# Hand-written engine orders throughout, the running-maximum rows as a bias column, VectorE's cast of a hidden chunk one chunk earlier, and a ring of six hidden chunks, in an fp32r decoder layer

### What does this kernel compute?

```python
# attention
qk = einsum('bthd,bshd->bhts', x @ Wq.T, x @ Wk.T * D**-0.5)      # H=16, D=8
attn = softmax(where(causal, qk, -inf)); qkv = einsum('bsdh,bhts->bthd', v, attn)
return (layernorm(qkv) * gamma + beta) @ Wo.T
# context attention
scores = einsum('bqd,bkd->bqk', q @ Wq.T + bq, ctx @ Wk.T) * E**-0.5
return softmax(scores) @ (ctx @ Wv.T + bv) @ Wo.T + bo
# feed-forward, F=512, 8 experts
gates = entmax_bisect(xt @ Wr + br); gates = where(gates > 1e-9, gates, 0)
h = relu(einsum('td,edf->etf', xt, W1) + b1[:, None, :])
out = einsum('etd,te->td', einsum('etf,efd->etd', h, W2) + b2[:, None, :], gates)
# the layer
x = x + attn(layernorm(x)); x = x + xattn(ctx, layernorm(x)); x = x + ffn(layernorm(x))
```

### Which lines change?

- HB goes from 4 to 6. To make room, h_hi and h_lo now lie over prob, and ones_bf and max_rows are gone.
- VectorE's step F1 (h_hi of an even chunk, then h_lo) is split into FH (h_hi) and F1 (h_lo); FH of an even chunk stands one chunk earlier, ahead of h_lo of the odd chunk before it.
- The fourth matmul of the K parts is gone. Its rows come as a column max_col, loaded by a DMA of 128 single elements on ScalarE's queue, and are added as the bias of part_hi on ScalarE; VectorE's scalar for the low rows becomes lo_k, LO_K + max_col, made once (lok.0).
- All lists are written out, with moves: seven casts of w1 and w2 instead of eleven stand ahead of T.1 on ScalarE; GpSimd makes the low parts in another order, three of them (w1.4, w2.5, w2.7) after R.2. TensorE's list has 86 fillers instead of 81; among them, in the hidden chunks, F2.8 has 14 instead of 13, and F2.12, F1.24, F1.27 and F1.40 have one each instead of none. Functions for making low parts of weights on VectorE are added, and no list calls them.

```diff
...
-HB = 4
+HB = 6
 
 
 PE_ORDER = """
-T.0@w QK.0@y+3 QK.6@s QK.3@m QK.1@t QK.4@w QK.2@y QK.5@m QK.7@s+1 V.0@y MAX.2@t+2 T.1@m+1 MAX.3@s MAX.5@w
+T.0@w QK.0@y+3 QK.3@m QK.6@s+1 QK.1@t QK.2@y QK.4@w QK.5@m+1 QK.7@s+1 MAX.2@t V.0@y+1 T.1@m+1 MAX.3@s MAX.5@w
 MAX.1@t MAX.0@s+1 MAX.4@w+1 kp.0@t+3 gwo.0@y+4 vp.0@s MT.0@w+2 QK.11@m QK.9@y QK.15@w QK.12@m QK.14@y QK.8@t
-QK.10@s QK.13@w V.1@m SC.0@t SC.1@w MAX.11@s MAX.10@t SC.2@w MAX.6@s MAX.9@t SC.3@w+1 MAX.7@s SC.4@t PV.0@m
-MAX.8@w SC.5@s SC.6@t ka.0@m SC.7@w MT.1@s PV.1@t vo.0@y+1 BT.0@t BT.1@m SC.8@w SC.9@s SC.10@t SC.11@w SC.12@s
-T.2@m SC.13@t SC.14@w WO.0@m PV.2@T+1 SC.15@w+1 T.4@S+1 PV.3@s XS.0@T BT.3@W BT.2@w PT.0@S+1 XO.0@m+4 T.3@s+3
-WO.1@T+5 XT.0@w+1 T.6@t LG.0@S+5 F1.0@m F1.1@t T.5@S F1.2@y F1.3@w F1.4@m XS.1@s+2 F2.0@T+8 F1.5@y F2.1 PT.1@s
-F1.6@m+1 F2.2 F1.7@W XO.1@w F2.3 F2.4@S+14 F2.5 F1.8@t F1.9@y F1.10@W+1 F2.6 F1.11@m GT.0@s T.7@w F2.7 F2.8@T+13
+QK.10@s QK.13@w+1 V.1@m SC.0@t SC.1@w MAX.11@s MAX.10@t SC.2@w MAX.6@s MAX.9@t SC.3@w MAX.7@s SC.4@t MAX.8@w
+PV.0@m SC.5@s SC.6@t ka.0@m SC.7@w MT.1@s PV.1@t+1 vo.0@y BT.0@t BT.1@m SC.8@w SC.9@s SC.10@t SC.11@w SC.12@s
+T.2@m SC.13@t SC.14@w WO.0@m PV.2@T+1 SC.15@w T.4@t+1 PV.3@s XS.0@T BT.3@y BT.2@W PT.0@S XO.0@T+4 T.3@s+3
+WO.1@T+5 XT.0@w+1 T.6@t+1 LG.0@S+5 F1.0@w F1.1@t T.5@S F1.2@y F1.3@w F1.4@m XS.1@s+2 F2.0@T+8 F1.5@y F2.1
+F1.6@m+1 PT.1@s F2.2 F2.3 F1.7@W XO.1@w F2.4@S+14 F2.5 F1.8@t F1.9@y F2.6 F1.10@W+1 GT.0@s T.7@w F1.11@m F2.7
+F2.8@T+14 F1.12@s F2.9 F1.13@t F2.10 LG.1@y F2.11 F1.14@s F1.15@t F2.12@y+1 XT.1@w F1.16@s F2.13 F1.17@t F2.14
+F1.18@s F2.15 F1.19@t F1.20@s F2.16@m F2.17 F1.21@W F1.22@s F2.18 F1.23@w F2.19 F2.20@y F1.24@W+1 F1.25@t F2.21
+F2.22 F1.26@S F2.23 GT.1@W F1.27@t+1 F2.24@T F1.28@s F2.25 F1.29@t F2.26 F2.27 F1.30@s F1.31@t F1.32@s F2.28@y
+F2.29 F1.33@t F1.34@s F2.30 F2.31 F1.35@t F2.32@W F1.36@w F2.33 F2.34 F1.37@m F2.35 F1.38@s F1.39@t F2.36@m
+F1.40@s+1 F2.37 F1.41@t F1.42@T F2.38 F1.43@t F2.39 F2.40@y F1.44@s F2.41 F1.45@t F1.46@s F2.42 F2.43 F1.47@t
+F2.44@W F2.45 F2.46 F2.47
 """.split()
 ACT_ORDER = """
-wqk.0 w4.0 wr.0 T.0 QK.0 QK.6 QK.3 QK.1 QK.2 w1.0 cT.0 w1.1 QK.5 QK.7 QK.4 w1.2 w2.0 V.0 w2.1 w1.3 w2.2 w1.4
-w1.5 w1.6 w2.3 T.1 w2.4 kp.0 w1.7 w2.5 w2.6 w2.7 vp.0 QK.11 QK.9 QK.15 QK.12 QK.14 QK.8 QK.10 QK.13 SC.0 SC.1
-V.1 SC.2 SC.3 SC.4 PV.0 SC.5 SC.6 SC.7 PV.1 ka.0 vo.0 SC.8 SC.9 SC.10 SC.11 T.2 SC.12 SC.13 SC.14 PV.2 SC.15 T.4
-PV.3 XS.0 PT.0 T.3 XT.0 T.6 F1.0 T.5 F1.1 F1.2 F1.3 F1.4 XS.1 F1.5 PT.1 F1.6 F1.7 Y.0 F1.8 F1.9 F1.10 GT.0 T.7
-Y.1 F1.11
+wqk.0 w4.0 T.0 QK.0 wr.0 QK.3 QK.6 QK.1 QK.2 w1.0 cT.0 QK.5 w1.1 QK.7 w1.2 QK.4 V.0 w1.3 w2.1 w2.0 w1.4 T.1 w2.2
+w2.3 w1.5 w2.4 kp.0 w1.6 w1.7 w2.5 w2.6 w2.7 QK.11 QK.9 vp.0 QK.15 QK.12 QK.14 QK.8 QK.13 QK.10 SC.0 SC.1 V.1
+SC.2 SC.3 SC.4 PV.0 SC.5 SC.6 SC.7 PV.1 ka.0 vo.0 SC.8 SC.9 SC.10 SC.11 T.2 SC.13 SC.14 SC.12 SC.15 T.4 PV.2
+PV.3 XS.0 PT.0 T.3 T.6 XT.0 F1.0 T.5 F1.1 F1.2 F1.3 F1.4 XS.1 F1.5 PT.1 F1.6 F1.7 Y.0 F1.8 F1.9 F1.10 GT.0 T.7
+Y.1 F1.11 F1.12 F1.13 F1.14 F1.15 XT.1 F1.16 F1.17 F1.18 Y.3 F1.19 F1.20 F1.21 F1.22 F1.23 F1.24 Y.4 F1.25 F1.26
+Y.5 GT.1 F1.27 F1.28 F1.29 F1.30 F1.31 F1.32 F1.33 F1.34 F1.35 F1.36 F1.37 F1.38 F1.39 F1.40 F1.41 F1.42 F1.43
+F1.44 F1.45 F1.46 F1.47
 """.split()
 DVE_ORDER = """
-S.0 S.1 N.0 wqk.0 T.0 w4.0 N.1 QK.0 QK.6 QK.3 wr.0 QK.1 QK.2 xwq.0 QK.7 QK.5 QK.4 MAX.2 cT.0 MAX.3 MAX.5 MAX.1
-MAX.0 MAX.4 T.1 gwo.0 MT.0 QK.11 QK.9 kp.0 vp.0 QK.15 QK.12 QK.14 QK.8 QK.13 QK.10 MAX.11 MAX.10 MAX.6 MAX.9
-MAX.7 MAX.8 MT.1 ka.0 BT.0 BT.1 vo.0 S.2 N.2 T.2 WO.0 S.4 N.4 T.4 XS.0 BT.3 BT.2 S.3 PT.0 N.3 XO.0 S.6 T.3 N.6
-WO.1 S.5 T.6 N.5 LG.0 T.5 F1.0 F1.1 XS.1 F1.2 F1.3 F1.4 PT.1 F1.5 F1.6 XO.1 S.7 GV.0 N.7 F1.7 F1.8 T.7 F1.9
-F1.10 F1.11
+S.0 S.1 N.0 wqk.0 T.0 w4.0 N.1 QK.0 lok.0 QK.3 QK.6 QK.1 wr.0 QK.2 xwq.0 QK.7 QK.5 QK.4 cT.0 MAX.2 MAX.3 MAX.5
+MAX.1 MAX.0 MAX.4 T.1 kp.0 gwo.0 MT.0 QK.11 QK.9 vp.0 QK.15 QK.12 QK.8 QK.14 QK.13 QK.10 MAX.11 MAX.10 MAX.6
+MAX.9 MAX.7 MAX.8 MT.1 ka.0 vo.0 BT.0 BT.1 S.2 N.2 T.2 WO.0 S.4 N.4 T.4 XS.0 BT.3 BT.2 S.3 PT.0 N.3 XO.0 S.6 T.3
+N.6 WO.1 S.5 T.6 N.5 LG.0 T.5 FH.0 F1.0 F1.1 XS.1 FH.2 F1.2 FH.4 F1.3 F1.4 F1.5 PT.1 FH.6 F1.6 XO.1 S.7 GV.0 N.7
+FH.8 F1.7 F1.8 T.7 FH.10 F1.9 F1.10 FH.12 F1.11 F1.12 F1.13 LG.1 FH.14 F1.14 FH.16 F1.15 F1.16 Y.0 FH.18 F1.17
+F1.18 Y.1 FH.20 F1.19 F1.20 F1.21 Y.2 FH.22 F1.22 F1.23 GV.1 FH.24 F1.24 FH.26 F1.25 F1.26 FH.28 F1.27 F1.28
+FH.30 F1.29 F1.30 F1.31 Y.3 Y.4 Y.5 FH.32 F1.32 FH.34 F1.33 F1.34 Y.6 F1.35 Y.7 FH.36 F1.36 FH.38 F1.37 F1.38
+Y.8 FH.40 F1.39 F1.40 FH.42 F1.41 F1.42 Y.9 FH.44 F1.43 F1.44 FH.46 F1.45 F1.46 F1.47 Y.10
 """.split()
 POOL_ORDER = """
-R.0 R.1 masks.0 w2.0 w1.0 w2.1 w1.1 w1.2 w1.3 w2.2 w1.4 w1.5 w2.3 w2.4 w1.6 w2.5 w2.6 w2.7 w1.7 R.2 R.4 R.3
-R.6 R.5 TH.0 R.7 TH.1
+R.0 R.1 masks.0 w1.3 w1.0 w2.0 w2.4 w2.1 w1.2 w1.5 w1.1 w1.7 w1.6 w2.2 w2.3 w2.6 R.2 w1.4 w2.5 w2.7 R.4 R.3 R.6
+R.5 TH.0 R.7 TH.1
 """.split()
...
-EVEN = FB * SOLO
-WEIGH_AFTER = {0: EVEN + 4, 1: EVEN + 5, 2: EVEN + 6, 3: EVEN + 18, 4: EVEN + 19, 5: EVEN + 20, 6: EVEN + 21}
-LOGITS_AT, RESIDUAL_AT, THRESHOLD_AT, GATES_AT = EVEN + 1, EVEN + 3, EVEN + 11, EVEN + 14
-def even_chunks():
-    for c in range(EVEN, NC + LAG):
-        if c < NC:
-            pe.append(f"F1.{c}@{'st'[c % 2]}")
-            act.append(f"F1.{c}")
-            dve.append(f"F1.{c}")
-        second = c - LAG
-        pe.append(f"F2.{second}" + (f"@{'myW'[u % 3] if u >= 2 * SOLO else 'my'[u % 2]}" if fb == 0 else ""))
-for order, chunks in zip((PE_ORDER, ACT_ORDER, DVE_ORDER), even_chunks()):
-    order += chunks
...
-        ones_bf = sb("ones_bf", [1, S], BF16)
-        max_rows = sb("max_rows", [1, P], BF16)
+        max_col = sb("max_col", [P, 1])
+        lo_k = sb("lo_k", [P, 1])
...
-        prob = sb("prob", [P, PG, NJ, 3 * P])
+        with nc.sbuf_tensor("prob", [P, PG, NJ, 3 * P], F32) as prob:
+            pass
+        h_hi = sb("h_hi", [P, HB, TOK], F32R)
+        h_lo = sb("h_lo", [P, HB, TOK], F32R)
-        h_hi = sb("h_hi", [P, HB, TOK], F32R)
-        h_lo = sb("h_lo", [P, HB, TOK], F32R)
...
-        w_made = {n: sem(f"{n}_made") for n in ("w1", "w2")}
+        w_made = {(n, by): sem(f"{n}_made_by_{by}") for n in ("w1", "w2") for by in ("pool", "dve")}
...
+
+        def weights_split(eng, name, e):
+
+            by, steps = ("dve", DVE_STEPS) if any(s[0:2] == (name, e) for s in DVE_STEPS) else ("pool", POOL_STEPS)
+            eng.wait_ge(w_made[name, by], place(steps, name, e))
...
-            pool.memset(ones_bf[:, :], 1.0).then_inc(max_rows_made, 1)
...
-                pool.wait_ge(row_loaded, 16)
-                pool.tensor_copy(max_rows[:, :], row[:, R_ONES:N_ROWS]).then_inc(max_rows_made, 1)
...
-                pool.wait_ge(w_hi["w1"], n + 1)
-                pool.tensor_tensor(w1_lo[:, n, :], w1_in[:, n, :], w1_hi[:, n, :], ALU.subtract).then_inc(w_made["w1"], 1)
+                pool.wait_ge(w_hi["w1"], place(ACT_STEPS, "w1", n))
+                pool.tensor_tensor(w1_lo[:, n, :], w1_in[:, n, :], w1_hi[:, n, :], ALU.subtract)\
+                    .then_inc(w_made["w1", "pool"], 1)
-                pool.wait_ge(w_hi["w2"], n + 1)
-                pool.tensor_tensor(w2_lo[:, k, :], w2_in[:, k, :], w2_hi[:, k, :], ALU.subtract).then_inc(w_made["w2"], 1)
+                pool.wait_ge(w_hi["w2"], place(ACT_STEPS, "w2", n))
+                pool.tensor_tensor(w2_lo[:, k, :], w2_in[:, k, :], w2_hi[:, k, :], ALU.subtract)\
+                    .then_inc(w_made["w2", "pool"], 1)
...
                 drained(pe, "T", b)
                 pe.wait_ge(wqk_made, 2)
                 w = [wst[:, k, kind, g * NJ * D:(g + 1) * NJ * D, :].rearrange("p c r -> p (c r)") for k in range(2)]
-                last = three(dst[:, 0:S], w, two(z, tokens(b)), stop=(kind == 0))
-                if kind == 1:
-
-                    pe.wait_ge(max_rows_made, 2)
-                    last = pe.matmul(dst[:, 0:S], max_rows[:, :], ones_bf[:, :], start=False, stop=True)
-                return last
+                return three(dst[:, 0:S], w, two(z, tokens(b)))
             def values_of(b, dst):
                 drained(pe, "T", b)
...
-                pe.wait_ge(w_made["w1"], e + 1)
+                weights_split(pe, "w1", e)
...
-                    pe.wait_ge(w_made["w2"], e + 1)
+                    weights_split(pe, "w2", e)
...
         def _(act):
             act.dma_start(par[:, 0:W_V], params[:, 0:W_V]).then_inc(wqk_loaded, 16)
             act.dma_start(row[:, :], rows).then_inc(row_loaded, 16)
+            act.dma_start(max_col[:, :], rows[0:1, R_ONES:N_ROWS].rearrange("o (p e) -> (o p) e", e=1)).then_inc(max_col_loaded, 16)
             def query_key_weights(_):
                 act.wait_ge(wqk_loaded, 16)
...
                 at = place(ACT_STEPS, "QK", n) - 1
                 if at >= 3:
                     drained(act, "QK", [s[1] for s in ACT_STEPS if s[0] == "QK"][at - 3])
```

(69 more changed lines are left out.)

### What does the profiler show before the change?

One profiled execution on the slowest core, in us unless ns is written; L12 is line 12 of the kernel. 1 busy time (PEld: TensorE's weight loads), 2 busy tenths in 40 slices (PEclk: granted clock), 3 DMA queues, 4 the chain that ended last, 5 costly groups with the idle time before them and its releaser, 6 DMA issues.

```text
span 125.0 us, 2581 instructions; the slowest of 8 cores (124.1 to 125.0 us)
## 1 busy us (share of the span) xinstructions
PE 117.3 (94%) x837; PEld 85.1 (68%) x837; DVE 94.5 (76%) x254; ACT 74.9 (60%) x164; POOL 43.8 (35%) x81
## 2 busy tenths in 40 slices
PE   6989999899999999998999999999999999989980
PEld 2357646686555675655559898899788888667960
DVE  1587999994884353536876988889997669999982
ACT  4246739986424648644123948868887677747730
POOL 7592019999991002020231784028810000000000
PEclk9999999999999999999999999999999999999996
DMA  3999993000000000000000000460002610000002
GB/s 85 225 243 316 307 332 125 0 10 3 5 0 0 0 16 0 0 5 0 0 3 0 0 0 8 141 195 0 0 5 87 205 46 0 0 5 3 0 0 84
DMA packets 4415, 7.67 MB, mean 61 GB/s; under 512 B 497, under 2 KB 3122, under 8 KB 4402
## 3 DMA queue, kind: packets, MB, share of 16 engines
q1 hardware_dynamic: 4256, 7.37, 20.1%
q10 hardware_dynamic: 146, 0.13, 0.4%
HBM read 5.07 MB, written 0.26 MB: 43 GB/s over the span
## 4 chain that ended last, share of the span: by engine, by line
PE 49%; DVE 16%; DMA 13%; issue 8%; SPq 6%; ACT 5%; POOL 1%; DVEq 0%
DMA w_in<-w 11%; PE psum L496 6%; PE psum L578 5%; PE psum L498 5%; PE psum L597 5%; PE psum L497 5%; PE psum L571 4%; PE psum L704 4%; DVE h_lo L1059 3%; SPq L372 3%; PE psum L701 3%; PE psum L702 2%; PE psum L554 2%; DVE y_sb L1112 2%; DMA gate_b<-gT 2%
## 5 line engine op out<-in xcount | busy, mean ns | idle before, releaser
L863 ACT ACTIVATE h_f<-psum,par 128x256 f32<-128x256 f32 (+1 forms) x48 | 25.2, 547 | 5.3 <-PE psum L498 4.6
L1059 DVE TENSOR_TENSOR h_lo<-h_f,h_hi 128x256 fp32r<-128x256 f32 (+1 forms) x48 | 23.9, 512 | 2.6 <-ACT h_f L863 1.7
L727 PE MATMUL psum<-idle_bf 128*128 128x512 bf16 x61 | 20.1, 437 | 1.2 <-DVE idle_bf L891 1.2
L862 ACT ACTIVATE h_hi<-psum,par 128x256 fp32r<-128x256 f32 (+1 forms) x24 | 13.2, 549 | 10.0 <-PE psum L498 8.2
L704 PE MATMUL psum<-h_lo,w_hi 128*128 128x256 f32 (+1 forms) x48 | 16.2, 338 | 1.1 <-DVE h_lo L1059 1.1
L1002 DVE TENSOR_REDUCE negmax<-psum 128x4 f32<-128x1024 f32 (+1 forms) x12 | 14.1, 1217 | 3.9 <-PE psum L554 3.9
L814 ACT ACTIVATE prob<-psum 128x768 f32<-128x768 f32 x16 | 12.2, 812 | 7.9 <-PE psum L578 7.9
L496 PE MATMUL psum<-f_t,w_hi 128*128 128x256 f32 (+1 forms) x48 | 16.5, 344 | 0.1
L701 PE MATMUL psum<-h_hi,w_lo 128*128 128x256 f32 (+1 forms) x48 | 15.6, 324 | 0.0
L498 PE MATMUL psum<-f_t,w_hi 128*128 128x256 f32 (+1 forms) x48 | 15.3, 318 | 0.0
L702 PE MATMUL psum<-h_hi,w_hi 128*128 128x256 f32 (+1 forms) x48 | 15.3, 318 | 0.0
(11 more groups left out here) (199 smaller groups left out, 237.4 us busy)
## 6 DMA issues: line engine op xcount, KB each, us to landing
w_in<-w SPq DMA_DIRECT2D x8, 512.0 KB, 12.0
gate_b<-gT SPq DMA_DIRECT2D x16, 128.0 KB, 2.4
par<-params SPq DMA_DIRECT2D x1, 411.0 KB, 5.8
x_t<-x SPq DMA_DIRECT2D x1, 256.0 KB, 3.5
out<-acc SPq DMA_DIRECT2D x2, 128.0 KB, 1.7
par<-params ACTq DMA_DIRECT2D x1, 128.0 KB, 3.7
c_t<-ctx_t SPq DMA_DIRECT2D x1, 64.0 KB, 5.6
stacks<-nm SPq DMA_DIRECT2D x4, 16.0 KB
```

Of the source, the lines that this page charges most:

```text
L727: pe.matmul(one[b], idle_bf[:, 0:P], idle_bf[:, :], start=True, stop=True)
L862: act.activation(h_hi[:, c % HB, t], src, ACT.Relu, bias=bias).then_inc(hhi_made[True], 1)
L863: act.activation(h_f[:, c % HB, t], src, ACT.Relu, bias=bias).then_inc(free[BANK["F1", c]], 1)
L1059: dve.tensor_tensor(h_lo[:, c % HB, t], h_f[:, c % HB, t], h_hi[:, c % HB, t], ALU.subtract)\
```

### What were the times without the change?

| | before |
|---|---|
| time, median of 3 runs | 127.11 us (127.02 to 127.52) |
| the profiled execution: own time / span of the slowest core | 126.82 us / 125.0 us |
| PE (TensorE matmuls) busy | 117.3 us, 94% |
| DVE (VectorE) busy | 94.5 us, 76% |
| ACT (ScalarE) busy | 74.9 us, 60% |
| POOL (GpSimd) busy | 43.8 us, 35% |

### What did the forecast say?

TensorE, busy 94% of the span, was taken to bound the kernel nearly everywhere the change acts. Terms 0.4 + 0.4 + 0.1 + 1.7 - 0.9 = 1.7 us, less 0.2 us, gave 1.5 us: 125.6 us, range 124.3 to 127.2 us.

### Faster or slower?

Change in run time: +2.9%.

| | before | after |
|---|---|---|
| time, median | 127.31 us (127.02 to 128.3) | 131.34 us (130.43 to 133.95) |
| ratio, with 95% interval | 1 | 1.029 (1.019 to 1.039) |
| span, median of the 8 cores of the profiled execution | 124.7 us | 128.0 us |
| granted TensorE clock of the cores, mean | 0.991 to 1.000 | 0.954 to 0.973 |

The change makes the kernel 2.9% slower, and the span of every core is longer than that of any core before (126.8 us or more against 125.0 us or less, in the profiled executions). The ratio is taken over the executions in which neither die ran at a lower clock than the other, which leaves out the one of 133.95 us.

The account below looks back on a forecast made before the run.

Parts of the forecast that it names:

- The sum: Whole kernel: gains 0.4, 0.4, 0.1 and 1.7 us less 0.9 us give 1.7 us, then 0.2 us off: 1.5 us.
- T.1's place ahead of four casts of ScalarE: Second sequence: T.1 moved ahead of four weight casts gains only 0.1 us, VectorE being busy with maxima until just before.
- The only rival on the other side: Hidden chunks: earlier cast delays h_lo, weight-load waits double to 6.6 us, about 128.5 us; slower by over 0.5%: 0.13.
- The fourth matmul of the K parts: Both sequences: removing eight bias matmuls, about 0.21 us each, gains 0.4 us in the first and 0.4 us in the second.
- The waits in the hidden chunks: Hidden chunks: 1.7 us of TensorE's 3.3 us of weight-load waits for h_lo go, by six chunks and the earlier cast.
- the ring's share: Hidden chunks: six chunks let ScalarE run ahead, ending waits such as one of 1.58 us; part of the 1.7 us gain.
- The five fillers: Hidden chunks: five more fillers at 0.21 us each hold 1.0 us, part inside remaining waits, so a loss of 0.9 us.
- The two terms: Hidden chunks: a gain of 1.7 us from shorter waits for h_lo and a loss of 0.9 us from five added fillers.

### Why was the prediction wrong?

The prediction was 125.6 us, with a range up to 127.2 us; the kernel took 131.34 us, 2.9% more than before.

**The cause.** The changed list of GpSimd puts three subtractions of weight parts (1.27 us each) behind rstd of the attention's output. VectorE normalises with that rstd at once, and its two operations take 2.49 us instead of 0.60 us while those subtractions run. TensorE waits 2.17 us for them, and its granted clock falls during this wait or just behind it and stands at 0.50 (1.2 GHz) for 7 or 10 us, by the core. With the three subtractions ahead of rstd, and everything else as changed (called the repaired kernel below), it took 0.988 of the time before (0.983 to 0.993). With nothing but three subtractions put behind rstd in the kernel before, it took 1.037 (1.029 to 1.045). With ten filler matmuls in the idle stretch of the changed kernel the clock stayed at 1.00 and the ratio was 1.001 (0.998 to 1.004). By the stretches of the traces, 1.8 us of the loss are the delay and 3.25 us the clock; 1.8 us of gains stand against them (0.6 and 0.3 us in the two stretches up to the output projection, 0.9 us in the hidden chunks), which leaves the 3.25 us that the sum of the stretches grew by.

The Trainium skill, "SBUF — State Buffer", section "Who interferes with whom", says that VectorE and GpSimd share a pair of ports, that `tensor_scalar` can take it for its faster mode, and that the second to issue blocks until the first has finished. The trace agrees: the operations of 341 ns took up to 1298 ns, the length of one subtraction. The Trainium skill, "TensorE: Matmul & The Clock Gate", section "Part 1: The HAM clock gate", ties the clock to how busy TensorE has recently been; the run with the fillers, in which only that idle stretch was filled, agrees. Why the clock of three single cores fell behind a wait of only 0.27 us, in variants of the repaired kernel (two with VectorE's cast back at its own chunk, one with a ring of four), stays open.

**The step that failed.** The sum left GpSimd out: of all the moves in the lists it priced fillers and T.1's place ahead of four casts of ScalarE, and the three low parts put behind rstd stood in it at nothing, without a reason. What they cost was 5.05 us: 1.8 us as a wait of TensorE and 3.25 us by its clock, for which the sum had no term either. The only rival on the other side was a late h_lo in the hidden chunks, with 128.5 us; the loss lay elsewhere. A sign was in the trace of before (core 3): the subtraction that makes the low part of wo on 128x128 elements took 1.26 us with GpSimd's subtractions running. The operation on 128x128 just ahead of it, beside the same subtractions but with one input in PSUM, took 0.34 us.

```profile
21.93 3.80 POOL L433 TENSOR_TENSOR w_lo<-w_in,w_hi 128x512 fp32r<-128x512 f32 x3
22.96 0.34 DVE L960 SCALAR_TENSOR_TENSOR gwo<-par,psum 128x128 f32<-128x128 f32 x1
23.34 1.26 DVE L962 TENSOR_TENSOR wo<-gwo,wo 128x128 fp32r<-128x128 f32 x1
```

**The fourth matmul of the K parts.** Predicted: a gain of 0.4 us in the first sequence, 0.4 us in the second, and 0.1 us for T.1's earlier place. Measured, over the stretches up to the output projection in the repaired kernel: 18.9 to 18.15 us and 23.0 to 22.7 us, together 1.05 us instead of 0.9 us; in other kernels with the same lists there the first stretch is up to 18.4 us, so 0.8 to 1.05 us. No run removes the fourth matmul alone, and none separates the 0.2 us that the prediction took off for the bias and the column's load.

**The waits in the hidden chunks.** Predicted: 1.7 us of waits go, by the ring of six and the earlier cast. Measured: the stretch gets 0.9 us shorter (54.6 to 53.7 us). The term was more than the trace of before could give: of the 3.3 us for which TensorE's weight loads wait for h_lo, its matmuls show 1.1 us as idle time. In the repaired kernel the weight loads wait 0.95 us and the matmuls not at all. The ring has no part in it: with a ring of four the stretch is 53.75 us. The cast of VectorE has: put back at its own chunk, it makes the stretch 54.7 us. ScalarE's wait of 1.58 us for a multiplied chunk, from which the ring's share was read, was not on the path: with the ring of four 1.4 us of such waits are back and cost nothing.

**The five fillers.** Predicted: 0.9 us of loss. Measured: none; without them the stretch is 53.7 us as well, and TensorE's weight loads wait 1.4 instead of 0.95 us for h_lo. The two terms missed in opposite directions, so their sum of 0.8 us came close to the 0.9 us measured by luck. The forecast of 125.6 us is 0.988 of the 127.11 us before; that the repaired kernel has just this ratio is in part the same luck.

### What carries over to other kernels?

Work of GpSimd that has slack isn't free where it runs beside VectorE's short operations on the path: look which instruction of GpSimd is running when a VectorE operation takes several times its usual length, and keep long ones out of the stretch behind a result that VectorE waits for. Where a wait of some 2 us opens on TensorE, price the clock as well as the wait (here 3.25 us beside 1.8 us). Filler matmuls in that gap are a cheap test of which of the two it is. And price a wait by the idle time of TensorE's matmuls (1.1 us here, and 0.9 us came back), not by that of its weight loads (3.3 us).

### What did the runs show of the hardware that was not expected?

- Two VectorE operations of 0.34 us each lasted 2.5 us together beside GpSimd subtractions of 128x512 f32; the same figure, 2.49 to 2.51 us, stands on every core of all three kernels that have this order.
- An idle stretch of 2.0 to 2.2 us on TensorE came with 1.2 GHz on all 8 cores, in either kernel around it. The fall began between 1.4 us before and 1.3 us after the matmul that ended the stretch, lasted 7 or 10 us, and cost the cores of the changed kernel about 2.5 or 3.5 us.
- Of the four kernels in which TensorE waits only 0.27 us at that place, two show the same fall of 7 us on single cores: cores 0 and 2 with VectorE's cast back at its own chunk, core 4 with the ring of four, 3 of 32 cores in all; it cost each about 2.5 us. What decides there stays open.
- Five filler matmuls of 0.21 us each, placed in waits of the hidden chunks, cost nothing that 8 cores' traces show (53.7 us with and without): the 0.3 us that they held up to chunk 42 was gone at the end.
